# A fused Fourier-mixing and LoRA-gated layer: products moved between engines, weights cast ahead, gate matmuls merged and the gates reordered

**Profile.** One profiled execution on the slowest core, in us unless ns is written; L12 is line 12 of the kernel. 1 busy time (PEld: TensorE's weight loads), 2 busy tenths in 40 slices (PEclk: granted clock), 3 DMA queues, 4 the chain that ended last, 5 costly groups with the idle time before them and its releaser, 6 DMA issues. The chain is left out here.

```text
span 1754.1 us, 15956 instructions; the slowest of 8 cores (1741.9 to 1754.1 us)
## 1 busy us (share of the span) xinstructions
PE 1273.3 (73%) x5920; PEld 540.1 (31%) x5920; DVE 779.1 (44%) x945; ACT 443.9 (25%) x442; POOL 223.5 (13%) x187
## 2 busy tenths in 40 slices
PE   3489999979999934434554424999983888888885
PEld 2334444334444401011110101444431444444442
DVE  3500000000000069999999950444442555555453
ACT  3411011110111155555645520000001233222322
POOL 1100000000000003443233440011110000000000
PEclk9999999989999966566656656999995899978887
DMA  6521222021222000000000029445542122221221
GB/s 105 93 47 25 36 37 37 12 37 36 36 37 36 13 2 0 0 1 0 0 0 1 0 31 169 100 109 119 120 98 72 37 72 73 73 72 37 73 73 48
DMA packets 21924, 86.24 MB, mean 49 GB/s; under 512 B 3008, under 2 KB 3144, under 8 KB 19800
## 3 DMA queue, kind: packets, MB, share of 16 engines
q0 software_dynamic: 21232, 84.98, 22.7%
q1 hardware_dynamic: 616, 0.23, 0.1%
HBM read 111.46 MB, written 25.17 MB: 78 GB/s over the span
## 5 line engine op out<-in xcount | busy, mean ns | idle before, releaser
L309 PE MATMUL PMAIN<-AR,OV 128*128 128x512 bf16 x2048 | 457.6, 382 | 39.0 <-ACT AR L335 13.6
L309 PEld LDWEIGHTS PMAIN<-AR,OV 128*128 128x128 bf16 x2048 | 197.3, 98 | 299.8 <-issue 75.9
L348 DVE TENSOR_TENSOR OV<-AR 128x2048 bf16<-128x2048 bf16 x32 | 39.2, 1225 | 492.7 <-ACT AR L338 492.7
L862 PE MATMUL PAUX<-AR 128*128 128x512 bf16 x1024 | 238.6, 396 | 0.0
L467 PE MATMUL PAUX<-AR,CMAT 128*128 128x512 bf16 x128 | 55.9, 567 | 151.7 <-DVE AR L523 141.4
L420 ACT ACTIVATE AR<-PAUX 128x1024 bf16<-128x1024 f32 x128 | 123.7, 1021 | 155.5 <-PE PAUX L467 154.2
L586 PE MATMUL PMAIN<-AR 128*128 128x512 bf16 x512 | 121.9, 401 | 40.0 <-DMA AR<-wot 40.0
L862 PEld LDWEIGHTS PAUX<-AR 128*128 128x128 bf16 x1024 | 102.5, 101 | 128.6 <-issue 19.9
L335 ACT ACTIVATE AR<-PMAIN 128x1024 bf16<-128x1024 f32 x32 | 32.7, 1023 | 414.5 <-PE PMAIN L309 414.5
L586 PE MATMUL PAUX<-AR 128*128 128x512 bf16 x512 | 111.8, 379 | 0.0
L483 POOL TENSOR_TENSOR AR<-AR 128x2048 bf16<-128x2048 bf16 x16 | 70.5, 4405 | 306.8 <-DVE AR L498 228.3
(11 more groups left out here) (117 smaller groups left out, 1220.7 us busy)
## 6 DMA issues: line engine op xcount, KB each, us to landing
AR<-x POOLq DMA_DIRECT2D x32, 512.0 KB, 5.4
out<-AR POOLq DMA_DIRECT2D x16, 1024.0 KB, 5.1
OV<-wqs POOLq DMA_DIRECT2D x16, 512.0 KB, 5.1
OV<-wkvs POOLq DMA_DIRECT2D x16, 512.0 KB, 5.3
AR<-wot POOLq DMA_DIRECT2D x16, 512.0 KB, 28.0
x1s<-AR POOLq DMA_DIRECT2D x16, 512.0 KB, 3.0
AR<-wt POOLq DMA_DIRECT2D x16, 512.0 KB, 7.7
AR<-x1s POOLq DMA_DIRECT2D x16, 512.0 KB, 6.1
```

Source lines behind the costliest of these rows:

```text
L309: ins = te.matmul(PMAIN[:, nn * 512:(nn + 1) * 512], lhsT, XCT[:, c * 2048 + nn * 512: c * 2048 + (nn + 1) * 512], start=(c == 0), stop=(c ...
L348: v.tensor_mul(SQ[h % 2], DEST[:, h * 2048:(h + 1) * 2048], DEST[:, h * 2048:(h + 1) * 2048]).then_inc(s_sq, 1)
L862: te.matmul(PAUX[:, nn * 512:(nn + 1) * 512], lhsT, WTB[:, c * 2048 + nn * 512: c * 2048 + (nn + 1) * 512], start=(c == 0), stop=False)
```

**Starting point.**

- median of 3 runs: 1755.4 us (1753.84 to 1755.66)
- profiled execution: 1755.59 us, span of its slowest core 1754.1 us
- busy, TensorE / VectorE / ScalarE / GpSimd: 1273.3 / 779.1 / 443.9 / 223.5 us
- 660 to 1010 us, inside `b2`: VectorE 339.02 of 350 us, TensorE 159.45, ScalarE 189.68, GpSimd 126.76
- 1320 to 1754 us, `d`: TensorE 338.67 of 434 us, VectorE 208.67, ScalarE 117.34; granted TensorE clock 0.83
- largest pieces of the chain that ended last: DMA from `x1s` 6%, VectorE line 746 2%, ScalarE line 798 2%

**Reference program.**

```python
def _L0_attn_ref(x, W_q, W_kv, W_o):          # 16 heads of 128
    q = (x @ W_q.T).reshape(B, S, H, hd); kv = (x @ W_kv.T).reshape(B, S, H, hd)
    qf = _l2_normalize_complex(jnp.fft.fft(q, axis=-1))
    kvf = jnp.cumsum(_l2_normalize_complex(jnp.fft.fft(kv, axis=-1)), axis=1)
    values_hat = jnp.fft.ifft(qf * kvf, axis=-1).real
    return values_hat.reshape(B, S, D) @ W_o.T
def _L0_ffn_ref(x, W, b, lora_A, lora_B, gate_w, gate_b):   # 8 experts of rank 16
    base = x_flat @ W.T + b
    topk_logits, topk_idx = jax.lax.top_k(x_flat @ gate_w.T + gate_b, 2)
    gates = jax.nn.softmax(topk_logits, axis=-1)
    # sum over the two chosen experts of gate * ((x A_e^T) B_e^T)
    return base + lora_update
x = x + _layernorm(_L0_attn_ref(_layernorm(x), W_q, W_kv, W_o))
x = x + _layernorm(_L0_ffn_ref(_layernorm(x), W, b, lora_A, lora_B, gate_w, gate_b))
```

**Modification.** Four things are changed. In `b2` the two products for the real part go from GpSimd to VectorE, and the real part is formed before the imaginary one; GpSimd issues, in their place, DMAs that cast W_o and W into bf16 copies in DRAM, and `c` and `d` load from those. In `d` the gate weights and the LoRA A weights are put side by side, so that one matmul of 136 columns per chunk replaces one of 8 and one of 128. VectorE runs the gates of tile t-1 behind the statistics of tile t instead of ahead of them, and ScalarE's square root and sigmoid change places likewise.

```diff
@@ block b2
+        @blk.gpsimd
+        def _(g):
+            for c in range(NCH):
+                g.dma_start(wotb_d.ap()[c * 128:(c + 1) * 128, :],
+                            wot_d.ap()[c * 128:(c + 1) * 128, :]
+                            ).then_inc(s_pcast, 16)
+            for c in range(NCH):
+                g.dma_start(wtb_d.ap()[c * 128:(c + 1) * 128, :],
+                            wt_d.ap()[c * 128:(c + 1) * 128, :]
+                            ).then_inc(s_pcast, 16)
...
-                        a.wait_ge(s_gprod, h)
...
-        @blk.gpsimd
-        def _(g):
-            for hh in range(NH):
-                g.wait_ge(s_scand, hh + 1)
-                g.wait_ge(s_fa, 6 * hh + 6)
-                g.wait_ge(s_fb, 6 * hh + 6)
-                if hh >= 2:
-                    g.wait_ge(s_cm, hh - 1)
-                g.tensor_tensor(T1G, QF_RE, KVC_RE, ALU.mult)
-                g.tensor_tensor(T2G, QF_IM, KVC_IM, ALU.mult
-                                ).then_inc(s_gprod, 1)
...
-                if h >= 1:
-                    v.wait_ge(s_gprod, h)
...
+                v.tensor_mul(T1, QF_RE, KVC_RE)
+                v.tensor_mul(T2, QF_IM, KVC_IM)
+                v.drain()
+                v.wait_ge(s_ifft, h)
+                v.tensor_sub(QV_RE, T1, T2)
+                v.drain()
                 v.tensor_mul(T1, QF_RE, KVC_IM)
                 v.tensor_mul(T2, QF_IM, KVC_RE)
                 v.drain()
-                v.wait_ge(s_ifft, h)
-                v.tensor_add(QV_IM, T1, T2)
-                v.drain()
-                v.wait_ge(s_gprod, h + 1)
-                v.tensor_sub(QV_RE, T1G, T2G).then_inc(s_cm, 1)
+                v.tensor_add(QV_IM, T1, T2).then_inc(s_cm, 1)
@@ block c
+            g.wait_ge(s_pcast, 16 * 2 * NCH)
             for c in range(NCH):
                 g.dma_start(WOTB[:, c * 2048:(c + 1) * 2048],
-                            wot_d.ap()[c * 128:(c + 1) * 128, :]
+                            wotb_d.ap()[c * 128:(c + 1) * 128, :]
                             ).then_inc(s_wog[c // 4], 16)
...
                     g.dma_start(WTB[:, t * 2048:(t + 1) * 2048],
-                                wt_d.ap()[t * 128:(t + 1) * 128, :]
+                                wtb_d.ap()[t * 128:(t + 1) * 128, :]
                                 ).then_inc(s_wt, 16)
@@ block d, VectorE
             for t in range(NT):
-                if t >= 1:
-                    gates_head(v, t - 1)
                 v.wait_ge(s_x1rp[t % 2], 16 * (t // 2 + 1))
...
                 v.bn_aggr(AGGR, STAT[:, :]).then_inc(s_st3, 1)
+                if t >= 1:
+                    gates_head(v, t - 1)
                 v.wait_ge(s_sq3, t + 1)
@@ block d, ScalarE
             for t in range(NT):
+                a.wait_ge(s_st3, t + 1)
+                a.activation(COLS[:, 0:1], AGGR4[:, 1:2], AF.Sqrt,
+                             bias=EPSC).then_inc(s_sq3, 1)
                 if t >= 1:
                     tt = t - 1
                     a.wait_ge(s_gate1, tt + 1)
                     a.wait_ge(s_xas, tt)
                     a.activation(COLS[:, 3:4], COLS[:, 7:8], AF.Sigmoid
                                  ).then_inc(s_gate2, 1)
-                a.wait_ge(s_st3, t + 1)
-                a.activation(COLS[:, 0:1], AGGR4[:, 1:2], AF.Sqrt,
-                             bias=EPSC).then_inc(s_sq3, 1)
@@ block d, TensorE
-                    te.matmul(PLG, lhsT, GWTB[:, c * 8:(c + 1) * 8],
+                    te.matmul(PXAG, lhsT, AGWB[:, c * 136:(c + 1) * 136],
                               start=(c == 0), stop=False)
-                    ins = te.matmul(PXA, lhsT, ABTB[:, c * 128:(c + 1) * 128],
-                                    start=(c == 0), stop=(c == NCH - 1))
-                    if c == NCH - 1:
-                        ins.then_inc(s_xamm, 1)
-                te.matmul(PLG, SELS[:, 0:128], GB16[:, :],
+                te.matmul(PXAG, SELS[:, 0:128], GB16[:, :],
                           start=False, stop=True).then_inc(s_gmm, 1)
```

More of the change, by code:

```diff
@@ L53, in build_nc @@
     wt_d = nc.dram_tensor("wt", [D, D], F32, kind="ExternalInput")
-    abt_d = nc.dram_tensor("abt", [128, D], F32, kind="ExternalInput")
+    agw_d = nc.dram_tensor("agw", [128, NCH * 136], F32, kind="ExternalInput")
     bbt_d = nc.dram_tensor("bbt", [128, D], F32, kind="ExternalInput")
-    gwt_d = nc.dram_tensor("gwt", [128, 128], F32, kind="ExternalInput")
     brow4_d = nc.dram_tensor("brow4", [4, 512], F32, kind="ExternalInput")
-    gb16_d = nc.dram_tensor("gb16", [16, 8], F32, kind="ExternalInput")
+    gb16_d = nc.dram_tensor("gb16", [16, 136], F32, kind="ExternalInput")
     cmat_d = nc.dram_tensor("cmat", [HD, HD], BF16, kind="ExternalInput")
@@ L66, in build_nc @@
     x1s_d = nc.dram_tensor("x1s", [S, D], BF16, kind="Internal")
+    wotb_d = nc.dram_tensor("wotb_s", [D, D], BF16, kind="Internal")
+    wtb_d = nc.dram_tensor("wtb_s", [D, D], BF16, kind="Internal")
     out_d = nc.dram_tensor("out", [S, D], F32, kind="ExternalOutput")
@@ L101, in build_nc @@
     SELS = OV1[0:16, 0:2048]
-    ABTB = OV1[:, 2048:4096]
+    AGWB = OV1[:, 1024:3200]
     BBTB = OV1[:, 4096:6144]
@@ L132, in build_nc @@
     FFNT = [AR3[:, 20480:22528], AR3[:, 22528:24576]]
-    GWTB = nc.alloc_sbuf_tensor("GWTB", [HD, HD], BF16)
     CMAT = nc.alloc_sbuf_tensor("CMAT", [HD, HD], BF16)
@@ L140, in build_nc @@
     BROW4 = nc.alloc_sbuf_tensor("BROW4", [4, 512], BF16)
-    GB16 = nc.alloc_sbuf_tensor("GB16", [16, 8], BF16)
+    GB16 = nc.alloc_sbuf_tensor("GB16", [16, 136], BF16)
     STAT = nc.alloc_sbuf_tensor("STAT", [128, 24], F32)
@@ L160, in build_nc @@
     PXA = PMAIN[:, 1024:1152]
-    PLG = PMAIN[:, 1536:1544]
+    PXAG = PMAIN[:, 1024:1160]
+    PLG = PMAIN[:, 1152:1160]
     PL3T = [PMAIN_B[:, 0:512], PMAIN_B[:, 1024:1536]]
@@ L187, in build_nc @@
     s_gmm = sm("s_gmm"); s_xamm = sm("s_xamm"); s_gprod = sm("s_gprod")
-    s_qkm = sm("s_qkm")
+    s_qkm = sm("s_qkm"); s_pcast = sm("s_pcast")
     s_gate1 = sm("s_gate1"); s_gate2 = sm("s_gate2")
@@ L568, in _ @@
                     g.dma_start(WTB[:, t * 2048:(t + 1) * 2048],
-                                wt_d.ap()[t * 128:(t + 1) * 128, :]
+                                wtb_d.ap()[t * 128:(t + 1) * 128, :]
                                 ).then_inc(s_wt, 16)
                 if t == NCH - 2:
-                    g.dma_start(ABTB, abt_d.ap()).then_inc(s_dsm, 16)
-                    g.dma_start(GWTB[:, :], gwt_d.ap()).then_inc(s_dsm, 16)
+                    g.dma_start(AGWB, agw_d.ap()).then_inc(s_dsm, 16)
         @blk.tensor
@@ L668, in _ @@
                 g.dma_start(WTB[:, c * 2048:(c + 1) * 2048],
-                            wt_d.ap()[c * 128:(c + 1) * 128, :]
+                            wtb_d.ap()[c * 128:(c + 1) * 128, :]
                             ).then_inc(s_wt, 16)
@@ L715, in gates_head @@
                 v.drain()
-                v.wait_ge(s_xamm, tt + 1)
                 v.tensor_mul(XAS.rearrange("p (a b) -> p a b", a=8),
@@ L825, in _ @@
         def _(te):
-            te.wait_ge(s_dsm, 48)
+            te.wait_ge(s_dsm, 32)
             te.wait_ge(s_const2, 32)
@@ L922, in make_in_maps @@
     A_allT = lA.reshape(128, D).T
-    abt = np.ascontiguousarray(
-        A_allT.reshape(NCH, 128, 128).transpose(1, 0, 2)).reshape(128, D)
+    comb = np.concatenate([A_allT.reshape(NCH, 128, 128),
+                           gw.T.reshape(NCH, 128, 8)], axis=2)
+    agw = np.ascontiguousarray(comb.transpose(1, 0, 2)).reshape(128, NCH * 136)
     bbt = np.ascontiguousarray(lB.transpose(0, 2, 1)).reshape(128, D)
-    gwt = np.ascontiguousarray(
-        gw.T.reshape(NCH, 128, 8).transpose(1, 0, 2)).reshape(128, 128)
     brow4 = np.ascontiguousarray(b.reshape(4, 512))
[L929 to L933, removed]
+    gb16 = np.zeros((16, 136), dtype=np.float32)
+    gb16[0, 128:136] = gb
+    shared = dict(wqs=wqs, wkvs=wkvs, wot=wot, wt=wt, agw=agw, bbt=bbt,
+                  brow4=brow4, gb16=gb16,
                   cmat=cs["cmat"], msin=cs["msin"], ident=cs["ident"],
```

**Predicted.** VectorE was taken to bound the Fourier stage, TensorE's wait for weights the projection, and a residual-to-residual chain over x1's reload the last stage: 1755 - 80 - 15 + 64 = 1724 us, range 1692 to 1755.

**Outcome.** The kernel now needs 2.6% less time.

The changed kernel takes 1711.56 us (median of 8 runs) beside 1755.81 us for the kernel before (10 runs): ratio 0.9741, 95% interval 0.9724 to 0.9759, that is 44 us faster. Both medians include a few runs in which one die was in a slower state; the ratio leaves those out. The profiled executions' spans are 1754.1 us and 1707.8 us, and the stages divide the 46.3 us between them.

The account below looks back on a forecast made before the run.

Parts of the forecast that it names:

- three terms: Whole kernel: Fourier stage 80 us saved, projection 15 us saved, last stage 64 us more, from 1755 to 1724 us.
- The Fourier stage: forecast 80 us: Fourier stage: each head about 5.4 us less on VectorE, a few tenths given back, 15 heads saving about 80 us.
- GpSimd's multiplies stretch VectorE's half-row ones: Fourier stage: without GpSimd's products, a head's four half-row multiplies on VectorE fall from about 10.3 to 2.4 us.
- ScalarE's evacuations give back a few tenths: Fourier stage: ScalarE's evacuations return a few tenths of the about 5.4 us saved per head.
- The projection: forecast 15 us: Projection stage: TensorE idles 40.0 us behind the weight load; cutting part of that saves an estimated 15 us.
- half the bytes read shorten the wait for the weights: Projection stage: half the bytes read cut part of TensorE's 40.0 us idle time, an estimated 15 us saved.
- The casts themselves hid in the Fourier stage: Fourier stage: the casts that serve the projection have this stage to hide in; no cost was given.
- The last stage: forecast 64 us more: Last stage: moved gates and the reappearing table load lengthen the chain by 4.3 us a tile, 15 times.
- 3.0 us for the gates less the square root: Last stage: 4.66 us of gates join the chain, the square root with its table load leaves: about 3.0 us more.
- 1.3 us for the load: Last stage: the table load of 1.28 us reappears on the chain before the second square root.
- The strongest way to the other side: Last stage: TensorE's lower clock adds 2 to 3 us a tile, heads save only 4: about 1785 us; slower 0.11.
- The merged gate matmuls: Last stage: merging them shortens TensorE, which is not on this chain; no size was given.

**Why the forecast was right, and where its sizes were off.**

The main cause of the 44 us is that GpSimd no longer multiplies beside VectorE in the Fourier stage: that stage went from 408.3 to 342.3 us, and with this part of the change alone the kernel took 63.8 us less than before. Casting the weights ahead shortened the projection by 26.3 us, and the new place of the gates lengthened the last stage by 46.0 us. The forecast was 1724 us, 31 us faster, in the right direction and range; it was the sum of three terms, each of the right sign and each off in size. That the total came within 13 us of the measured one is in part luck: the Fourier stage gave 14 us less than forecast, the projection 11 us more, and the last stage took 18 us less.

- **The Fourier stage: forecast 80 us, measured 66.** The step that GpSimd's multiplies stretch VectorE's half-row ones holds. When GpSimd multiplied a dummy tile whose result nobody awaited, the four multiplies of a head went from 0.69 us each to 9.3 us in all, and the head from 20.5 to 25.8 us. The Trainium skill's page "SBUF — State Buffer", section "SBUF: two separate sides", says that a VectorE operation with two inputs in SBUF and a GpSimd operation that reads SBUF take a shared pair of ports as an exclusive lock for the whole instruction. These traces agree: two multiplies lasted 8.13 us, until GpSimd's two, 3.60 and 3.86 us, were through, and the next two took 1.28 us together.
- The step that was mis-sized in it is "ScalarE's evacuations give back a few tenths": the head fell by 4.0 us (24.42 to 20.45), not by 5.4, so 1.4 us was given back. The four multiplies, 0.69 us each, are spread over 3.9 us (816.95 to 820.88 us), because they wait for the inverse norms that ScalarE evacuates. Those come late: VectorE, which now forms the whole product, holds the buffers of q's transforms longer, ScalarE waits 2.86 us for them and TensorE 3.18 us behind it; TensorE then goes on at a granted clock of 0.56, and its inverse transform, ahead of the inverse norms, takes 3.2 us in place of 1.9. Filling that idle time with 12 unneeded matmuls kept the clock at 1.00, brought the head to 19.07 us, almost the 19.0 us that a gain of 5.4 us would give, and the kernel some 18 us lower. The first and the last head gained 5.2 and 5.4 us, which makes up the 66.
- **The projection: forecast 15 us, measured 26.3.** The step, that half the bytes read shorten the wait for the weights, was right, and its estimate too small. All of the gain lies in the first tile, the only one that follows the weight load: it ended 61.2 us after the load's first issue before (1040.41 to 1101.63 us), 35.0 us after the change (974.38 to 1009.33 us). TensorE's wait fell from 40.0 to 19.4 us, and the tile's own matmuls, which the forecast left out, from 23.9 to 18.2 us, at a granted clock of 0.72 in place of 0.62. Without the casts the projection took 281.2 us, nearly the old 283.1, and the kernel some 30 us more than with them. The casts themselves hid in the Fourier stage, as forecast: heads took 20.49 us without them and 20.45 us with them.
- **The last stage: forecast 64 us more, measured 46.** The mechanism held: the gates came onto the chain, the first square root's table load left it, and the load came back before the second square root. With only ScalarE's order put back (sigmoid ahead of the square root), a tile's period fell from 28.34 to 27.5 us: the load left the chain (1.2 us), and the first square root came 0.3 us later. With VectorE's order put back as well, the period fell to 24.5 us, the stage to 424.4 us and the kernel by some 51 us.
- What was off in it is the size of a tile's loss, forecast at 3.0 us for the gates less the square root and 1.3 us for the load, and the count of 15 tiles. Over the last 13 periods the mean is 24.71 us before (1384.51 to 1705.69 us) and 28.34 us after (1290.82 to 1659.28 us), 3.6 us more. By pieces of the chain: from the end of the statistics to the normalisation 2.4 us before and 5.1 after, 2.7 more; from there to the end of the residual 11.9 and 13.3, 1.4 more; from there over the reload to the end of the next statistics 10.4 and 10.0, 0.4 less. That last piece the forecast took as unchanged from one tile (its 2.73 us of waiting belong to the tile ahead of the gates that it read; behind them it was 2.53 us); before the change it went from 9.8 to 11.4 us, after it from 9.9 to 10.2 us. Why the old reloads varied more was not tried. The first two tiles lost nothing: they start 3.8 us earlier on the bf16 weights, and the second one's statistics no longer follow gates.
- The Trainium skill's page "ScalarE: Activation LUTs", section "What ACT_TABLE_LOAD costs", counts a drain of about 1380 ns beside the load's 1283 ns. Here the load began 0.08 us after the statistics that it waited for had ended (1533.15 us), it took 1.28 us, and the square root began 0.01 us after it (1533.23 + 1.28 to 1534.52 us), so only the load was paid, and the measurement decides.
- **The strongest way to the other side did not come.** It was that TensorE, idling longer, is granted a lower clock in the last stage and adds 2 to 3 us a tile, while the heads save only 4 us. The heads did save 4.0 us. But the granted clock of the last stage only went from 0.84 to 0.82, and the kernel before shows what the lower level costs a tile: from the normalisation over the transposes a tile took 4.63 us at a granted clock of 1.00, the 2.4 GHz level (1510.67 to 1515.30 us), and another 5.14 us at 0.50, the 1.2 GHz level (1534.56 to 1539.70 us): 0.5 us more, not 2 to 3.
- **The merged gate matmuls** were said to be off the chain. The stage with them and the old order of the gates is 6.2 us shorter than before (424.4 and 430.6 us), of which 3.8 us can be the earlier start; the matmuls were not tried alone, and what is theirs of the rest stays open.

**What to carry to other kernels.**

Before giving GpSimd a share of VectorE's elementwise work, look at what VectorE runs at that moment: if its own instructions stretch by about GpSimd's time, the share is not free, and taking it back can be worth more than the work it hid. A step that fills a wait for a transfer on the chain (here the gates, during the reload) is free where it stands and lengthens the chain anywhere behind that wait (here by some 3 us a tile for gates of 4.5 us, as a square root left the chain in exchange); and when a function changes place on ScalarE, follow where its table load reappears. An engine that is not the bottleneck can still set the period if an idle gap lowers its clock just ahead of work that others await.

**What the runs showed of the hardware that was not expected.**

- A prefix sum of one row on VectorE, 4.40 us alone, took 7.75 us while GpSimd multiplied without a pause, and a full-row multiply 4.62 us in place of 1.22 us: not only the half-row multiplies are stretched.
- A drain on GpSimd behind 32 casting DMAs held it for 137 us, to 784 us. The slowest cast landed 138.1 us after its issue, and the last was issued at 645 us, so the drain seems to have waited for the casts; that was not tested.
- Extra matmuls that nobody needs made the kernel some 18 us faster, by keeping TensorE from a 3.2 us gap in each head.
